# Second attention of a two-layer block: heads stacked in two row halves, row maxima folded in by DMA, loads in four parts

### What does this kernel compute?

```python
Q = x @ wq + bq; K = x @ wk + bk; V = x @ wv + bv      # x: (B, S, E) = (4, 1024, 256)
Q = Q.reshape(B * H, S, D)                             # H = 16, D = 16, no transpose before it
K = K.reshape(B * H, S, D)
V = V.reshape(B * H, S, D)
scores = einsum('bqd,bkd->bqk', Q, K) / sqrt(D)
ctx = einsum('bqk,bkd->bqd', softmax(scores, axis=-1), V).reshape(B, S, E)
out = layernorm(ctx @ wo + bo + x) * gamma + beta
```

### What does the change do?

Nothing is changed outside the second attention but two more semaphores that are never cleared (22 to 24). In it:

- A slot of qs and ks now holds two pairs, one in partitions 0 to 63, one in 64 to 127 ("h"). The three parts lie in 48 rows without gaps; row 48 of each half is ones in ks and the maxima in qs; the other rows aren't read. There are 8 such "supers" in three slots.
- A block is 16 units: two heads (gp), one half of the queries (hf), both halves of the rows, four 128-query tiles: 32 blocks, 512 units as before. Unit s takes row half s % 2. The transposed products of a step take the other half.
- PE's order in a step s: first plain product of unit s, a transposed product of unit s - 26, second plain product, second transposed product; after every second step the values products, two units later than before; then other steps. LAG is 16 + 10 = 26 units.
- b_t has three banks (RING), b_o one (512 columns), and o, nmax, max_rows, rsum are double. Context is done per block (four transposes), contextT and project per two blocks.
- POOL's fold is replaced by four small DMAs per block, issued by POOL, from max_rows to row 48 (512 B per 128 queries). PE's first transposed product of a block waits for them, VectorE's copy of block b + 2 for those of b.
- SP loads a super in four parts (half h, then queries or keys), each after the DMAs of a certain block's maxima have landed (from super 2 on); the values follow the keys. The phase before now loads a whole super (two pairs) and waits for it.
- w_in is waited for at the first project. The programs have no loops any more.

```diff
-ST = 3 * BL
+HR = P // 2
+ST = 3 * DH
+QK_IN, V_IN = 16 * 12, 16 * 2
+def load_part(eng, c, h, n, stack, parts, loaded):
+    for b, part in enumerate(((0, 0, 1), (0, 1, 0))[n]):
+        at = HR * h + DH * b
+        src = parts[n][part][2 * c + h].rearrange("(c d) (n t) -> d n c t", d=DH, n=NG)
+        eng.dma_start(stack[at:at + DH].bitcast(F32).rearrange("p n (c t) -> p n c t", c=PC), src).then_inc(loaded, 16)
...
-            load_pair(sp, 0, qs[0], ks[0], v_first, parts, values, first_in, first_in)
+            for h in range(2):
+                load_part(sp, 0, h, 0, qs[0], parts, first_in)
+                load_part(sp, 0, h, 1, ks[0], parts, first_in)
+                load_values(sp, 0, h, v[0], values, first_in)
             for s in range(2):
                 keep(STEPS - 1, s)
-            sp.wait_ge(first_in, ONE + 16 * 7)
+            sp.wait_ge(first_in, ONE + QK_IN + V_IN)
...
-                nc.gpsimd.memset(ks[a][:].bitcast(F32), 0.0).then_inc(k_zero, 1)
-                nc.gpsimd.memset(ks[a][ST:P].bitcast(F32), 1.0).then_inc(stack_zero, 1)
-                nc.gpsimd.memset(qs[a][0:ST].bitcast(F32), 0.0).then_inc(stack_zero, 1)
+                for h in range(2):
+                    rows = slice(HR * h + BL, HR * h + HR)
+                    nc.gpsimd.memset(ks[a][rows].bitcast(F32), 1.0).then_inc(k_ones, 1)
...
-    LAG = 4
+    UB = 2 * 2 * HQ
+    LAG = UB + 10
     SETS = 3
+    RING = 3
...
+        if s % UB == 1 and UB < s < UNITS + UB:
+            uses.append(("maxima", s // UB - 1))
+        b, j = (s - LAG) // UB - 1, (s - LAG) % UB
+        if 0 <= b < BLOCKS and j == 5:
+            uses.append(("context", b))
+        if 0 <= b < BLOCKS and b % 2:
+            uses += [("contextT", b // 2)] * (j == 8) + [("project", b - 1)] * (j == 11) + [("project", b)] * (j == 13)
...
+                for h in range(2):
+                    for n, stack in enumerate((qs[a], ks[a])):
+                        if c >= 2:
+                            b = 4 * (c - 2) + 2 * (c > 2) + 2 * h + n
+                            sp.wait_ge(max_in[b % 2], 64 * (b // 2 + 1))
+                        load_part(sp, c, h, n, stack, parts, qk_in[a])
+                    load_values(sp, c, h, v[a], values, v_in[a])
...
+                pool.wait_ge(use_read, ONE + use_place["maxima", b] + 1)
+                for h in range(2):
+                    at = HR * h + ST
+                    for n in range(2):
+                        first = UB // 2 * h + HQ * n
+                        src = max_rows[b % 2][first:first + HQ].bitcast(F32)
+                        dst = q_cols[at:at + 1, 2 * gp + n].rearrange("o (q p) -> o q p", p=P)
+                        pool.dma_start(dst, src).then_inc(max_in[b % 2], 16)
...
-                nc.gpsimd.tensor_tensor(qs[c % SLOTS][ST:P, n].rearrange("p (t q) -> p t q", t=QT),
-                                        max_rows[ST:P, n].unsqueeze(1).broadcast_to([P - ST, QT, P]),
-                                        tile_rows[ST:P], ALU.mult).then_inc(fold_ready, 1)
...
+            for s in range(STEPS):
+                back = s - LAG
+                if s < UNITS:
+                    c = s // (4 * UB)
+                    if s % (4 * UB) == 0 and c > 0:
+                        pe.wait_ge(qk_in[c % SLOTS], ONE + QK_IN * (c // SLOTS + (c % SLOTS > 0)))
+                    slot_of(use_place["scores", s])
+                    scores(s, 0)
+                if 0 <= back < UNITS:
+                    scores_T(back, 0)
+                if s < UNITS:
+                    scores(s, 1).then_inc(use_done, 1)
+                if 0 <= back < UNITS:
+                    scores_T(back, 1)
+                if back >= 4 and back % 2 == 0 and back <= UNITS + 2:
+                    weigh(back // 2 - 2)
+                for kind, arg in step_uses(s):
+                    if kind != "scores":
+                        other[kind](arg)
```

More of the change, by code:

```diff
@@ L1691, in _, with weights, outputs @@
-            steps(act, step)
+            def weights(back, n):
+                w, k = 2 * back + n, back // 2
+                h = 1 - back % 2
+                act.wait_ge(sT_done, ONE + w + 1)
+                if back % 2 == 0 and n == 0 and k >= SETS:
+                    act.wait_ge(pv_done, ONE + k - SETS + 1)
+                nc.scalar.activation(probT[k % SETS][2 * h + n][:], b_t[w % RING][:], ACT.Exp, scale=SCALE).then_inc(exp_ready, 1)
+            def outputs(b):
+                act.wait_ge(pv_done, ONE + RB * (b + 1))
+                if b >= 2:
+                    act.wait_ge(use_done, ONE + use_place["context", b - 2] + 1)
+                nc.scalar.activation(o[b % 2][:], b_o[:], ACT.Copy).then_inc(o_ready, 1)
@@ L1774, in _, with slot_of, scores @@
-            pe.wait_ge(w_in, ONE + 16 * QT)
-            steps(pe, step)
+            def slot_of(use):
+                if use >= 2:
+                    pe.wait_ge(use_read, ONE + use - 1)
+                return b_s[use % 2]
+            def scores(s, kh):
+                c, h, n, q = score_unit(s)
+                a, rows = c % SLOTS, slice(HR * h, HR * h + ST)
+                slot = b_s[use_place["scores", s] % 2]
+                return nc.tensor.matmul(slot[:, HALF * kh:HALF * (kh + 1)], qs[a][rows, n, P * q:P * (q + 1)],
+                                        ks[a][rows, n, HALF * kh:HALF * (kh + 1)], start=True, stop=True)
@@ new lines, in scores_T @@
+            def scores_T(back, n):
+                w, b, j = 2 * back + n, back // UB, back % UB
+                c, gp, hf = block_of(b)
+                a, h, kt = c % SLOTS, 1 - j % 2, j // 2
+                rows = slice(HR * h, HR * h + ST + 1)
+                if j == 0 and n == 0:
+                    pe.wait_ge(max_in[b % 2], 64 * (b // 2 + 1))
+                if w >= RING:
+                    pe.wait_ge(exp_ready, ONE + w - RING + 1)
+                nc.tensor.matmul(b_t[w % RING][:], ks[a][rows, 2 * gp + n, P * kt:P * (kt + 1)],
+                                 qs[a][rows, 2 * gp + n, HALF * hf:HALF * (hf + 1)], start=True, stop=True).then_inc(sT_done, 1)
@@ new lines, in maxima, with context @@
+            def maxima(b):
+                slot = slot_of(use_place["maxima", b])
+                pe.wait_ge(use_read, ONE + use_place["scores", UB * (b + 1) - 1] + 1)
+                nc.tensor.transpose(slot[:, 0:P], nmax[b % 2][:], g.ident[:]).then_inc(use_done, 1)
+            def context(b):
+                slot = slot_of(use_place["context", b])
+                pe.wait_ge(o_ready, ONE + b + 1)
+                for q in range(HQ):
+                    last = nc.tensor.transpose(slot[:, P * q:P * (q + 1)], o[b % 2][:, P * q:P * (q + 1)], g.ident[:])
+                last.then_inc(use_done, 1)
@@ new lines, in _ @@
+            other = {"maxima": maxima, "context": context, "contextT": context_T, "project": project}
+            for s in range(STEPS):
+                back = s - LAG
[13 more added lines that the diff above has]
+                    weigh(back // 2 - 2)
+                for kind, arg in step_uses(s):
+                    if kind != "scores":
+                        other[kind](arg)
```

329 lines of the change are left out of this document (118 added, 211 removed).

### What did one profiled run look like?

The page is one execution under the profiler, slowest core; times in us unless marked ns, Lnnn a source line. Parts: engine busy times, 40 slices in busy tenths (PEclk is TensorE's granted clock), DMA queues, the critical chain, the costliest instruction groups (busy, mean ns, idle before and its releaser), DMA issues. The chain is left out here.

```text
span 2947.1 us, 48674 instructions
## 1 busy us (share of the span) xinstructions
PE 2451.9 (83%) x15530; PEld 1559.7 (53%) x15531; DVE 1685.9 (57%) x2646; ACT 1013.3 (34%) x1877; POOL 523.1 (18%) x499
## 2 busy tenths in 40 slices
PE   3898888759989999996987589999999999954233
PEld 2666666558845555554876445545455455424122
DVE  4776777444423333332663277777777777618663
ACT  2444444213200000001222216666666666641001
POOL 2000000016100000001335111111111111101016
PEclk9999999659999999998998859999999999985557
DMA  6000000136521111112326973564474374011016
GB/s 200 2 0 0 0 0 0 64 128 214 187 89 34 36 36 34 34 36 82 107 79 225 217 60 29 36 45 36 31 50 36 33 50 35 1 54 55 9 57 200
DMA packets 213482, 193.01 MB, mean 65 GB/s; under 512 B 112810, under 2 KB 189266, under 8 KB 211314
## 3 DMA queue, kind: packets, MB, share of 16 engines
q1 hardware_dynamic: 198386, 140.07, 26.8%
q0 software_dynamic: 12672, 34.62, 3.9%
q10 hardware_dynamic: 2304, 16.78, 1.5%
HBM read 109.62 MB, written 81.79 MB: 65 GB/s over the span
## 5 line engine op out<-in xcount | busy, mean ns | idle before, releaser
L1625 DVE TENSOR_REDUCE a_nmax<-banks 128x1 f32<-128x1024 f32 x512 | 602.5, 1218 | 187.9 <-PE banks L1707 187.8
L1682 ACT ACTIVATE ga_probT<-banks 128x512 f32<-128x512 f32 x1024 | 555.8, 595 | 356.1 <-PE banks L1737 353.2
L1737 PE MATMUL banks<-a_qs,a_ks 128*128 128x512 f32 x1024 | 372.0, 440 | 18.4 <-ACT ga_probT L1682 8.6
L1707 PE MATMUL banks<-a_ks,a_qs 96*128 96x512 f32 x1024 | 310.2, 422 | 39.0 <-DMA ga_wo<-in_L_attn_wo_dram 29.5
L1737 PEld LDWEIGHTS banks<-a_qs,a_ks 128*128 128x128 f32 x1024 | 180.7, 193 | 211.4 <-ACT ga_probT L1682 179.8
L1183 PE MATMUL banks<-m_w,rb_xT 128*128 x576 | 289.1, 625 | 0.0
L1658 POOL TENSOR_TENSOR a_qs<-ga_max_rows,a_tile_rows 32x1024 fp32r<-32x1024 f32 x64 | 151.5, 2368 | 763.0 <-DVE ga_max_rows L1631 763.0
L1750 PE MATMUL banks<-ga_probT,a_v 128*32 128x512 f32 x2048 | 275.0, 609 | 0.9 <-ACT ga_probT L1682 0.9
L1707 PEld LDWEIGHTS banks<-a_ks,a_qs 96*128 96x128 f32 x1024 | 192.6, 199 | 116.3 <-DVE a_nmax L1625 34.1
L1165 ACT ACTIVATE rb_silu<-banks 128x512 f32<-128x512 f32 x72 | 43.0, 597 | 516.6 <-PE banks L1183 516.6
L1030 PE MATMUL banks<-sh_xnT,sh_w 128*128 128x512 f32 x768 | 183.3, 398 | 25.1 <-DVE sh_w L943 16.2
(11 more groups left out here) (295 smaller groups left out, 3544.3 us busy)
## 6 DMA issues: line engine op xcount, KB each, us to landing
sh_xnT<-xnT_parts ACTq DMA_DIRECT2D x16, 1024.0 KB, 5.8
sorted_rows<-wa_zero SPq DMA_DIRECT2D x1, 9216.0 KB, 29.1
rb_xb<-sorted_rows POOLq DMA_DIRECT2D x72, 128.0 KB, 2.3
sorted_out<-rb_yb SPq DMA_DIRECT2D x72, 128.0 KB, 1.7
xnT_parts<-np_parts SPq DMA_DIRECT2D x8, 1024.0 KB, 4.5
m_w<-in_L_ffn_rw_dram SPq DMA_DIRECT2D x2, 4096.0 KB
values<-pg_v SPq DMA_DIRECT2D x16, 512.0 KB, 2.7
a_qs<-queries_rounded SPq DMA_DIRECT2D x32, 256.0 KB, 8.9
```

The source lines that it names most:

```text
L1625: nc.vector.tensor_reduce(nmax[:, gr, ST + q:ST + q + 1], slot[:], axis=AX.X, op=ALU.max, negate=True).then_inc(use_read, 1)
L1682: nc.scalar.activation(probT[(NS * pc + k) % SETS][n][:], b_t[h % 2][:], ACT.Exp, scale=SCALE).then_inc(exp_ready, 1)
L1707: last = nc.tensor.matmul(slot[:, HALF * hf:HALF * (hf + 1)], qs[a][0:ST, gr, P * q:P * (q + 1)], ks[a][0:ST, gr, HALF * hf:HALF * (hf + 1 ...
L1737: nc.tensor.matmul(b_t[h % 2][:], ks[a][:, n, P * k:P * (k + 1)], qs[a][:, n, HALF * hf:HALF * (hf + 1)], start=True, stop=True).then_inc( ...
```

### What were the times without the change?

| | us |
|---|---|
| Median of three runs (lowest, highest) | 2943.66 (2939.41, 2945.37) |
| The profiled execution: its time, its span | 2948.7, 2947.1 |
| PE busy over the span | 2451.9 (83%) |
| PE's weight loads busy | 1559.7 (53%) |
| VectorE busy | 1685.9 (57%) |
| ScalarE busy | 1013.3 (34%) |
| POOL busy | 523.1 (18%) |

### Faster or slower?

Run time went down by 2.6%.

The kernel after takes 2863.97 us (median of 8 runs, 2857.13 to 2876.24) where the kernel before, run beside it, takes 2943.93 (8 runs, 2934.90 to 2946.75): ratio 0.9738, 95% interval 0.9718 to 0.9757. That is 80 us less, inside the range, with 114 forecast.

What follows compares the result with a forecast made beforehand. Two bounds of 3.09 us a repeat were taken in the second attention: TensorE's products and a loop through ScalarE. Terms -116 + 14.7 - 15.4 + 3 = -114 us gave 2830 us from median 2943.66, range 2765 to 2915.

Steps and rivals of the forecast that it cites:

- Two score products at a time: Second attention: plain and transposed products overlap on two row halves, 0.22 us a pair; PE's repeat becomes 2.2 us.
- rival 1: Score products: the halves don't overlap, PE keeps 3.04 us a repeat; 2936 us, within 2925 to 2955; chance 0.12.
- Third bank: Transposed products wait for the exponential three back, not two; the loop through ScalarE becomes 2.71 us, VectorE close behind.
- Extras per pair: Maxima, context, copy, transpose and projection steps that cut into the repeats: 4.0 us a pair against 5.2.
- the main part: Back half of the second attention: 47.4 us a pair against 54.6, so 758 against 874, 116 us less.
- Start: Before the stage: loading two pairs adds 20 us, the moved output-weights wait saves 5.4; net +14.7 us.
- Front without back: First plain to first transposed product: lag falls from 36 units to 26, 34.2 us against 49.6, -15.4.
- The fold by DMA: Four small DMAs per block replace POOL's product; landing about 3 us, covered except block 0's, 0 to 8 us, taken 3.
- The clock: TensorE in the second attention: sparse work has held the full clock once it was there.
- rival 3: TensorE's clock falls to half for a third of the repeats, adding 110 us: 2940 to 2980 us; chance 0.07.
- No cost: Removed memsets and loops cost nothing; the tail (copy, context, projection) changes by about zero.
- Its own signs: For: values products every 2.7 us, paired starts, VectorE idle 10% or less; against: PE waits naming small DMAs, clock 0.5.

Runs made afterwards that it cites:

- experiment 1: The changed kernel with the transposed products of a step on the same row half as its plain products: 3121.18 us, ratio 1.0613.
- experiment 2: The kernel of experiment 1 with maxima, context, transposes and projections moved behind even steps: 2904.23 us, ratio 0.9868.
- experiment 10: The kernel of experiment 4 with the values products cut in two parts by queries, one behind each step: 2806.19 us, ratio 0.9538.
- experiment 3: The changed kernel with two banks for the transposed products instead of three: 2938.66 us, ratio 1.0011.
- experiment 5: The changed kernel with VectorE's row maximum over the first 512 of 1024 keys only: 2829.58 us, ratio 0.9626.
- experiment 4: The changed kernel with maxima, context and projections one step later, behind even steps: 2833.60 us, ratio 0.9620.
- experiment 8: The kernel of experiment 4 with ScalarE's copy to o one unit earlier: 2817.25 us, ratio 0.9589.
- experiment 9: The kernel of experiment 4 with values products in two parts by row half: 2987.33 us; also with half-key maxima 2971.09, or with first values matrices loaded later 2982.98.
- experiment 7: The changed kernel with SP's loads of later pairs no longer waiting for the small DMAs of the maxima: 2880.96 us, ratio 0.9806.

### Why was the prediction right, and where it was not?

*Two score products at a time: right.* Pairs start 0.01 us apart. The 0.11 us for a second load in line was not there: both halves' loads start together, which with the rest as forecast gives 2.71 - 0.11 = 2.60, and 2.61 was measured. The row at 2026.54 is a load for rows whose product started at 2026.43 and lasts 0.49. The rule of the Trainium skill weighed in the prediction ("TensorE: Matmul & The Clock Gate", Part 3, "The mechanism": a load overlaps only where row groups differ) does not agree with that row. The wider sentence just ahead of it there also lets a load go ahead into a background weight buffer, and with that the row agrees. The 3.04 us of rival 1 did not happen. Experiments 1 and 2 price the concurrency at 0.23 us a repeat or more. One size was off without harm: a pair takes 0.33 us in experiment 10 (two in 0.66), not 0.22. The change hides this behind the loop through ScalarE; in experiment 10 it keeps TensorE's step at 1.23.

*Third bank: right, and it is the part that counts* (experiment 3: 3.09 without it). The loop through ScalarE is the one forecast, and VectorE close behind it is not the bound (experiment 5).

*Extras per pair: mis-sized.* This is the step that cost the forecast its accuracy. It was 4.0 us, "most stand where PE has 0.5 us of slack in the new loop"; 8.3 were measured, 1.1 for each of two maxima, two context and two projection steps, where 0.1, 0.3 and 0.5 were taken, 0.56 for each of two copies, where 0.8 was, and 0.6 for the context transposes, as taken. The slack was read off TensorE's time alone. But a score slot is free only after a 1.22 us maximum, and behind an odd step no values products stand in which it could finish. 16 x 4.3 = 69 us, less 16 x 1.6 = 26 for the shorter bare repeat, is 43 of the 50 us by which the main part missed; the half clock at its end is worth some 11 (see below), and this sum is not closer than that. Experiments 4 and 5 each shorten the wait for the maxima, by 30 and 34 us; with the copy's wait gone too (experiment 8) it is 47.

*Start: right in size*, +15.6 for +14.7, but in part by luck: its working, some 3 us for each load on SP, is not borne out, as two loads fewer did not shorten it (experiment 9). *Front without back: right*, 38.4 us for 34.2 + 3. *The fold by DMA: right*, one wait of 3.5 us at block 0, where 3 was taken, and none later. The landing was not "about 3" but one of two values, 1.6 us with the loads held and 12 at block 0 beside them, near the upper bound of the earlier trace rows; what the held loads are for shows in experiment 7.

*The clock: partly wrong.* The prediction took the full clock as kept once it is there, from the earlier trace rows. In the middle that held; the last 30 us ran at 0.50 in the profiled execution, 11 us. It is rival 3 at the edges only. Experiment 1 shows that rival 3 was nearer than its chance of 0.07 suggests.

*No cost: right* for the tail (-0.8 us). The -5.0 us ahead of the stage were not forecast, and their cause was not looked into.

*Its own signs.* The prediction named two as proof against it, and both came, if small: TensorE waits for the small DMAs (3.5 us, once), and the clock shows 0.50 at the two edges. Two of its signs in favour did not come either: VectorE is idle 16% of the middle (busy 83.8 of 100 us), not 10% or less, which is the mis-sized extras again, and three of four transposed products start with a plain one, not each.

*Not told apart.* The lag, the loads in parts, the fold by DMA and the programs without loops were not undone one by one, and no run has a third bank in the layout of the kernel before.

### What carries over to other kernels?

Price an extra step by the wait that it brings to the instruction behind it (who frees the slot that it needs, and when did that one start), not by its own length; moving such steps by one place was worth 30 us, over a third of what the whole change gave. Where one engine's order holds a long block (here 1 us of values products) inside a loop through another engine, cut it along the free dimension (27 us won here) and not across the strips that run side by side (154 us lost here). The pairs without the third bank were worth nothing, the third bank with the pairs taken apart lost 178 us (or gained 39, with the extras moved), and both together gave 80 us, so a half-made change is no test of it. A median over all DMAs of a kind hides the few that matter: here 1.6 us for most and 12 for those that met loads.

### What did the runs show of the hardware?

- Weight loads of two row halves start within 0.01 us of each other, each 0.18 us long, and a load starts 0.11 us after a product on the same rows has started that lasts 0.49.
- Products on two column strips of 32 take as long as on four (1.05 and 1.06 us). The Trainium skill's "TensorE: Matmul & The Clock Gate", Part 3, "Measured speedup vs the span model", has the span of packed tiles as one product's length plus about 4 ns for each further tile. Two strips more should then add 8 ns, an estimate from that figure, and the 0.01 us between these rows agrees.
- TensorE's granted clock was 0.57 and 0.69 on average in two stretches of 100 us in which the trace has TensorE busy 96.7 and 96.9 us (experiment 1), and 1.00 with the same products in another order and 96.5 us busy (experiment 2).
- Small DMAs of 2 KB on POOL's queue land in 1.6 us where SP's loads are held back, and in 12 us where loads of 256 KB are under way, though those stand on SP's queue (experiment 7).
- A second maximum over 1024 keys that is ready when the first runs adds 1.14 us (two in 2.36), one that has to wait for its product 1.23 (four in 4.91, experiment 10).
